# Relative attention: the bias of far tiles folded into one side, the band added by GpSimd, totals inverted by GpSimd

**Profile.** One profiled execution on the slowest core, in us unless ns is written; L12 is line 12 of the kernel. 1 busy time (PEld: TensorE's weight loads), 2 busy tenths in 40 slices (PEclk: granted clock), 3 DMA queues, 4 the chain that ended last, 5 costly groups with the idle time before them and its releaser, 6 DMA issues. The chain is left out here.

```text
span 5494.2 us, 62604 instructions
## 1 busy us (share of the span) xinstructions
PE 3906.9 (71%) x18005; PEld 1650.2 (30%) x18005; DVE 3454.3 (63%) x6653; ACT 3022.9 (55%) x3182; POOL 1794.1 (33%) x1565
## 2 busy tenths in 40 slices
PE   4425656456564277787678786579899999999997
PEld 2213443334343022221122222332233333333332
DVE  4417777677876456675466673200487878877876
ACT  1003555535655145677356575224577777777775
POOL 0024555435654345678356686000100000000000
PEclk9767877677776567799577798789999999999998
DMA  4641221311212233320332410240100000000000
GB/s 166 208 171 57 72 101 42 114 55 69 87 58 103 79 81 91 97 69 11 84 95 59 116 33 28 107 155 23 39 7 17 17 7 18 18 17 6 18 7 31
DMA packets 232731, 361.39 MB, mean 66 GB/s; under 512 B 51904, under 2 KB 173300, under 8 KB 222164
## 3 DMA queue, kind: packets, MB, share of 16 engines
q1 hardware_dynamic: 209252, 245.21, 15.0%
q0 software_dynamic: 21520, 111.93, 5.7%
q10 hardware_dynamic: 1632, 0.39, 0.0%
HBM read 227.43 MB, written 129.65 MB: 65 GB/s over the span
## 5 line engine op out<-in xcount | busy, mean ns | idle before, releaser
L1132 POOL TENSOR_TENSOR a_probs<-a_probs,a_FFT 128x1536 f32<-128x1536 f32 (+1 forms) x320 | 944.8, 2965 | 603.4 <-ACT a_probs L1210 603.0
L1339 DVE CUSTOM_DVE_ANT_0 a_trash<-a_max_ps,a_FF 128x512 f32<-128x512 f32 (+3 forms) x1280 | 734.0, 607 | 265.2 <-PE a_max_ps L1249 242.2
L1812 ACT ACTIVATE a_ring<-a_t_ps 128x1024 f32<-128x1024 f32 x512 | 520.0, 1024 | 314.2 <-PE a_t_ps L1866 313.4
L1249 PE MATMUL a_max_ps<-a_kg,a_qg 96*128 96x512 bf16 (+3 forms) x1280 | 481.1, 418 | 274.1 <-DVE a_part_max L1339 157.1
L1859 PE MATMUL a_t_ps<-a_qg,a_kg 64*128 64x512 f32 x2048 | 597.0, 661 | 82.7 <-ACT a_ring L1812 65.3
L1210 ACT ACTIVATE a_probs<-a_t_ps 128x1536 f32<-128x1536 f32 (+1 forms) x320 | 401.1, 1253 | 355.9 <-PE a_t_ps L1270 355.0
L1948 DVE TENSOR_TENSOR a_ring<-a_ring,a_shift 128x2048 f32<-128x2048 f32 x256 | 584.0, 2283 | 2.2 <-ACT a_shift L1817 2.2
L1231 ACT ACTIVATE a_probs<-a_probs 128x2048 f32<-128x2048 f32 (+1 forms) x320 | 525.2, 1650 | 75.9 <-POOL a_probs L1132 47.0
L1934 DVE TENSOR_TENSOR a_m<-a_m,a_ring 128x2048 f32<-128x2048 f32 x192 | 439.4, 2288 | 156.3 <-ACT a_ring L1812 115.1
L1821 ACT ACTIVATE a_ring<-a_ring 128x2048 f32<-128x2048 f32 x256 | 488.4, 1908 | 63.0 <-DVE a_ring L1948 62.8
L1892 PE MATMUL a_pv_ps<-a_ring,a_vg 128*32 128x512 f32 x2048 | 491.9, 600 | 4.8 <-ACT a_ring L1821 4.8
(11 more groups left out here) (280 smaller groups left out, 5808.6 us busy)
## 6 DMA issues: line engine op xcount, KB each, us to landing
a_FFT<-FFK SPq DMA_DIRECT2D x56, 256.0 KB, 2.6
a_qg<-QS SPq DMA_DIRECT2D x32, 384.0 KB, 8.5
a_kg<-KS SPq DMA_DIRECT2D x8, 1536.0 KB, 9.3
a_kg<-KS SPq DMA_DIRECT2D x8, 1152.0 KB, 7.6
XT<-l_ln_xt SPq DMA_DIRECT2D x16, 512.0 KB, 2.6
p_xt<-XT POOLq DMA_DIRECT2D x16, 512.0 KB, 5.3
V<-p_v SPq DMA_DIRECT2D x8, 1024.0 KB, 6.0
a_vg<-V SPq DMA_DIRECT2D x16, 512.0 KB, 8.0
```

Of the source, the lines that this page charges most:

```text
L1132: pool.tensor_tensor(out, out, FFT[:, J:J + 1, c0:CHUNK].broadcast_to([P, GH - HELD, CHUNK - c0]), ALU.subtract).then_inc(t_added[1], 1)
L1249: pe.matmul(max_ps[:, k % 2, 0:w], qg[0:ROWS, u, h, t * P:(t + 1) * P], kg[0:ROWS, u, h, ch * CHUNK:ch * CHUNK + w], start=True, stop=True ...
L1339: dve.tensor_tensor_reduce(trash[:, k % 2, 0:w], max_ps[:, k % 2, 0:w], FF[:, t, ch * CHUNK:ch * CHUNK + w], 1.0, -BIG, ALU.subtract, ALU.max,
L1812: act.activation(ring[:, i % RING, s], t_ps[:, s], ACT.Copy).then_inc(t_copied[s], 1)
```

**Old kernel.**

| | us |
|---|---|
| median of 3 runs (lowest to highest) | 5498.26 (5493.27 to 5498.28) |
| the profiled execution's own time | 5495.85 |
| span in the profile | 5494.2 |
| TensorE busy, weight loads apart | 3906.9 (71%) |
| VectorE busy | 3454.3 (63%) |
| ScalarE busy | 3022.9 (55%) |
| GpSimd busy | 1794.1 (33%) |

**Task.**

```python
seq = jnp.arange(n)
dist = jnp.clip(seq[None, :] - seq[:, None], -MAX_POS, MAX_POS) + MAX_POS   # MAX_POS = 10
bias = conv[:, dist]                                                        # conv: (8, 21)
attn = jax.nn.softmax(dots + bias[None], axis=-1)
out = jnp.einsum('bhij,bhjd->bhid', attn, v)
```

**Modification.** The constant of one far side is taken off all scores of a query row, which the softmax doesn't see: in the first two query chunks of 512 the side after the diagonal becomes zero, in the last two the side before it. Key tiles that lie wholly on that side, 40 of 64 for each two heads, have no product of depth 12 left. The band is no longer a TensorE product: GpSimd adds it to the scores in the SBUF ring, for 176 key tiles in all, after ScalarE's copy and before VectorE's maximum. The totals are inverted by GpSimd's power with exponent -1, in place of ln and exp on ScalarE; VectorE's Newton step stays. `bias_operands` makes ten patterns of constants where it made six.

```diff
-STEP0, NSTEP = 1, 6
+NSTEP = 5
...
-            pool.affine_select(out=near_before[:], in_=near_before[:], compare_op=ALU.is_gt, fill=0.0, base=STEP0,
+            pool.affine_select(out=side[:, 0], in_=side[:, 0], compare_op=ALU.is_gt, fill=0.0, base=1,
                                pattern=[[-1, NSTEP]], channel_multiplier=1).then_inc(masks, 1)
-            pool.affine_select(out=near_after[:], in_=near_after[:], compare_op=ALU.is_gt, fill=0.0, base=-STEP0,
+            pool.affine_select(out=side[:, 1], in_=side[:, 1], compare_op=ALU.is_gt, fill=0.0, base=0,
                                pattern=[[1, NSTEP]], channel_multiplier=-1).then_inc(masks, 1)
+            pool.affine_select(out=same[:, 0], in_=same[:, 0], compare_op=ALU.not_equal, fill=1.0, base=1,
+                               pattern=[[-1, NSTEP]], channel_multiplier=1).then_inc(masks, 1)
+            pool.affine_select(out=same[:, 1], in_=same[:, 1], compare_op=ALU.not_equal, fill=1.0, base=0,
+                               pattern=[[-1, NSTEP]], channel_multiplier=1).then_inc(masks, 1)
...
+            first, last = cb[0:4, :, 0], cb[0:4, :, NREL - 1]
+            dve.tensor_tensor(left[:, 0], first, last, ALU.subtract).then_inc(split, 1)
+            dve.tensor_scalar(left[:, 1], last, -1.0, None, ALU.mult).then_inc(split, 1)
+            dve.tensor_tensor(left[:, 2], last, first, ALU.subtract).then_inc(split, 1)
+            dve.tensor_scalar(left[:, 3], first, -1.0, None, ALU.mult).then_inc(split, 1)
             dve.wait_ge(split, 4)
-            dve.wait_ge(masks, 2)
-            over = lambda a: a[:].rearrange("t (a w) -> t a w", a=1).broadcast_to([4, NH, NSTEP])
-            part = lambda i, r: cb_parts[0:4, i, :, r:r + 1].broadcast_to([4, NH, NSTEP])
+            split3(dve, split, 4, left[:], parts[:, 0], parts[:, 1], parts[:, 2], rest[:])
+            dve.wait_ge(split, 8)
+            dve.wait_ge(masks, 4)
+            over = lambda mask, v: mask[:, v].rearrange("t (a w) -> t a w", a=1).broadcast_to([4, NH, NSTEP])
+            part = lambda i, n: parts[:, i, n].rearrange("t (h a) -> t h a", a=1).broadcast_to([4, NH, NSTEP])
             for i in range(3):
-                if i:
-                    dve.wait_ge(far_done, i)
-                dve.tensor_tensor(far_half[:], over(near_before), part(i, 0), ALU.mult).then_inc(far_half_done, 1)
-                dve.tensor_tensor(far[:, i], over(near_after), part(i, NREL - 1), ALU.mult).then_inc(far_half_done, 1)
-                dve.wait_ge(far_half_done, 2 * i + 2)
-                dve.tensor_tensor(far[:, i], far[:, i], far_half[:], ALU.add).then_inc(far_done, 1)
+                for v in range(2):
+                    if i:
+                        dve.wait_ge(far_done, 2 * i - 1 + v)
+                    dve.tensor_tensor(far_half[:, v], over(side, v), part(i, 2 * v), ALU.mult).then_inc(far_half_done, 1)
+                    dve.tensor_tensor(far[:, i, :, v], over(same, v), part(i, 2 * v + 1), ALU.mult).then_inc(far_half_done, 1)
+                    dve.wait_ge(far_half_done, 4 * i + 2 * v + 2)
+                    dve.tensor_tensor(far[:, i, :, v], far[:, i, :, v], far_half[:, v], ALU.add).then_inc(far_done, 1)
...
+        def band_of(q4, J):
+            q0 = q4 * CHUNK
+            return max(J * P - BAND, q0), min(J * P + P + BAND, q0 + CHUNK)
+        near = lambda q4, J: 4 * q4 - 1 <= J <= 4 * q4 + 4
+        near_to = lambda q4, J: sum(near(q4, n) for n in range(J + 1))
+        bands_to = lambda u, J: sum(near_to(n % 4, NT - 1) for n in range(u)) + near_to(u % 4, J)
+        def far_step(q4, J):
+            if q4 < 2:
+                return max(J - 4 * q4, -1) + 1 if J <= 4 * q4 + 3 else None
+            return NSTEP + min(J - 4 * q4, 4) if J >= 4 * q4 else None
...
+            pool.memset(minus[:], -1.0).then_inc(filled, 1)
             pool.dma_start(bias_row[:], b_out.rearrange("(a n) -> a n", a=1).broadcast_to([P, D])).then_inc(b_loaded, 16)
+            pool.wait_ge(filled, 5)
             pool.wait_ge(far_loaded, 4 * 16)
             pool.tensor_copy(xk[:], far[:].rearrange("p g (d a) -> p g d a", a=1).broadcast_to([P, 2, NX, P])).then_inc(far_wide, 1)
             pool.wait_ge(b_loaded, 16)
             pool.tensor_tensor(X[:], X[:], bias_row[:].rearrange("p (a n) -> p a n", a=1).broadcast_to([P, NB * NT, D]), ALU.add).then_inc(biased, 1)
+            pool.wait_ge(fixed_loaded, 13 * 16)
+            def add_band(i, s):
+                u, j = divmod(i, PAIRS)
+                q4, J = u % 4, 2 * j + s
+                if not near(q4, J):
+                    return
+                lo, hi = band_of(q4, J)
+                piece = ring[:, i % RING, s].rearrange("p (h q) -> p h q", h=2)[:, :, lo - q4 * CHUNK:hi - q4 * CHUNK]
+                pool.wait_ge(t_copied[s], i + 1)
+                hold(pool, c)
+                pool.tensor_tensor(piece, piece, bk[:, 2 * heads(u):2 * heads(u) + 2, lo - J * P + BAND:hi - J * P + BAND], ALU.add).then_inc(banded, 1)
+            def invert_totals(u):
+                pool.wait_ge(total_copied, 2 * u + 2)
+                after(pool, y_set, u)
+                hold(pool, c)
+                pool.tensor_tensor(recip[:], total[:], minus[:].broadcast_to([P, CHUNK]), ALU.pow).then_inc(recip_set, 1)
+            for i in range(NI + 24):
+                for u in units_at(i, 20):
+                    invert_totals(u)
+                if i < NI:
+                    add_band(i, 0)
+                    add_band(i, 1)
...
-            def invert_totals(u):
+            def copy_totals(u):
                 if u == 0:
-                    act.wait_ge(filled, 4)
+                    act.wait_ge(filled, 5)
                 act.wait_ge(pv_done, PAIRS * (u + 1))
                 after(act, y_set, u)
                 for h in range(2):
                     act.activation(total[64 * h:64 * h + 32], pv_ps[64 * h + 32:64 * h + 64, u % 2], ACT.Copy).then_inc(total_copied, 1)
-                act.wait_ge(total_copied, 2 * u + 2)
-                act.activation(recip[:], total[:], ACT.Ln).then_inc(log_done, 1)
-                act.wait_ge(log_done, u + 1)
-                act.activation(recip[:], recip[:], ACT.Exp, scale=-1.0).then_inc(recip_set, 1)
...
-                near = list(pieces(J * P - BAND, J * P + P + BAND, q4 * CHUNK, (q4 + 1) * CHUNK))
-                out = lambda h, a=0, b=CHUNK: t_ps[:, s, h * CHUNK + a:h * CHUNK + b]
+                step = far_step(q4, J)
+                out = lambda h: t_ps[:, s, h * CHUNK:(h + 1) * CHUNK]
                 for h in range(2):
-                    pe.matmul(out(h), kg[own(h), g % 2, J * P:(J + 1) * P], qg[own(h), u % 2, :], start=True, stop=False)
-                for h in range(2):
-                    for lo, hi in near:
-                        off, q0 = J * P - BAND, q4 * CHUNK
-                        pe.matmul(out(h, lo - q0, hi - q0), c.ident[:], bk[:, 2 * p + h, lo - off:hi - off], start=False, stop=False)
-                for h in range(2):
-                    r, step = row(2 * p + h), min(max(J - 4 * q4, -1), 4) + 1
-                    last = pe.matmul(out(h), xk[r:r + XR, (2 * p + h) // 4, step, :], xq[r:r + XR, :], start=False, stop=True)
+                    last = pe.matmul(out(h), kg[own(h), g % 2, J * P:(J + 1) * P], qg[own(h), u % 2, :], start=True, stop=step is None)
+                if step is not None:
+                    for h in range(2):
+                        r = row(2 * p + h)
+                        last = pe.matmul(out(h), xk[r:r + XR, (2 * p + h) // 4, step, :], xq[r:r + XR, :], start=False, stop=True)
...
                     dve.wait_ge(t_copied[s], i + 1)
+                after(dve, banded, bands_to(u, 2 * j + 1))
```

More of the change, by code:

```diff
@@ L1602, in bias_operands @@
         cb = sb("b_cb", [P, NH, NREL])
-        cb_rest = sb("b_cb_rest", [P, NH, NREL])
-        cb_parts = sb("b_cb_parts", [P, 3, NH, NREL], BF16)
+        left = sb("b_left", [4, 4, NH])
+        rest = sb("b_rest", [4, 4, NH])
+        parts = sb("b_parts", [4, 3, 4, NH], BF16)
         band = sb("b_band", [P, NH, BW])
         tile_of = sb("b_tile_of", [4, CHUNK], BF16)
[L1607 to L1610, removed]
+        side = sb("b_side", [4, 2, NSTEP])
+        same = sb("b_same", [4, 2, NSTEP])
+        far_half = sb("b_far_half", [4, 2, NH, NSTEP], BF16)
+        far = sb("b_far", [4, 3, NH, 2, NSTEP], BF16)
         loaded, ext_steps, ext_stored, band_loaded, band_done, filled, masks, split, far_half_done, far_done, stored = (
@@ L1620, in _ @@
             sp.dma_start(EXT, ext[:].rearrange("p h l -> p (h l)")).then_inc(ext_stored, 16)
-            sp.wait_ge(masks, 3)
+            sp.wait_ge(masks, 5)
             sp.dma_start(TO, tile_of[:]).then_inc(stored, 16)
@@ L1627, in _ @@
                                  ap=[[NH * L - 1, P], [L, NH], [1, BW]])).then_inc(band_loaded, 16)
-            sp.wait_ge(far_done, 3)
+            sp.wait_ge(far_done, 6)
             for n in range(3):
```

(29 more changed lines are left out.)

**Forecast.** TensorE was taken to bound the kernel before, with VectorE a second floor after: 45 us per unit with its waits, 1440 us for a stage of about 1590, saving 150 to 165 us; predicted 5335 us, range 5250 to 5440.

**Effect.** Change in run time: +44.7%.

The changed kernel takes 7956.51 us (median of 4 runs, 7949.94 to 7968.07) against 5495.77 us before: a ratio of 1.4468, 95% interval 1.4435 to 1.4502. It is 2461 us slower; 5335 us had been predicted.

What follows compares the result with a forecast made beforehand.

Steps and rivals of the forecast that it cites:

- the price of the power: GpSimd's inversion of the totals over 512 elements: no row priced it; estimated at two to four times an addition's 1.1 us, 2 to 5 us.
- strongest way to the other side: Power takes some 15 us, VectorE and bands behind it stand 11 us more per unit; kernel 5560 us; slower 0.13.
- The 300 us off TensorE and off ScalarE's block: Work and waits removed from the stage, of which 150 to 165 us were expected to be saved.
- 210 us of removed products: TensorE: 176 key tiles lose the band product, about 110 us; 320 lose the product of depth 12, about 100 us.
- up to 90 us of waits for ScalarE: TensorE waits 3.0 us per unit for a score copy during ScalarE's table loads, ln and exp; removed over 32 units.
- the second floor: VectorE doesn't become lighter: 40 us of each unit, 1280 us, beside TensorE's about 1290 us; its waits are added.
- the baseline: The stage before the change: about 1590 us for 32 units, 49.7 us each.
- a little: Band additions on GpSimd, 0.6 us per key tile, delay the maximum of each pair at the diagonal slightly; no size given.

**Why the prediction was wrong.**

**The step that failed was the price of the power.** The prediction had no row for GpSimd's power over 512 elements of each partition and took two to four times an addition, 2 to 5 us. It takes 82.7 us, 162 ns per element against 2.13 ns for an addition of a large tile: 76 times. It is the main cause of the measured outcome. VectorE waited 81.4 us per unit, 2604 us over 32 units, where it had waited 2.7 us per unit for ScalarE's ln and exp, 86 us in all. The difference, 2518 us, is more than the whole 2461 us. With ScalarE's inversion put back alone the kernel took 5456.42 us; with the power as the only change it took 8004.04 us; with the power of half the columns, 6652.06 us.

**Why nothing hides it.** The prediction's strongest way to the other side, with a chance of 0.13 for slower, had the mechanism: VectorE, and the bands behind the power in GpSimd's queue, stand still. It gave the power 15 us and the kernel 5560 us, by 51 to 52 us per unit. (Its sum is off too: 11 us more on the prediction's own 45 us are 56 us per unit, about 5700 us.) Of the two that stand still VectorE is enough: with the power as the only change GpSimd had no bands, and the loss was there. VectorE works its list in order, so the shift of the next pair waits behind the normalization; ScalarE's exponentials and TensorE's products follow. Sixteen powers that no engine waited for, 1320 us of them, cost the kernel before only 0.29%, so contention is not the reason. Even with a normalization placed later, a power of 82.7 us per unit would exceed the 48.8 us that a unit took before, and GpSimd would set the pace; that wasn't run.

**The 300 us off TensorE and off ScalarE's block.** The prediction counted 210 us of removed products and up to 90 us of waits for ScalarE (TensorE's products waited 65.3 us there in all; the 3.0 us that it read were a weight load's, and the product behind it waited 2.07), and expected 150 to 165 us of the 300 to arrive, VectorE being the second floor at 45 us per unit. With an addition in the power's place, as the nearest to a cheap inversion, the stage ran at 45.4 us per unit (nine units in 408.9 us by the starts of the maximum's reduction), as forecast (38.8 us of it busy time of VectorE and 6.6 us its waits, where the sum had 40 and 5), but the kernel gained 107 us. The term that was mis-sized is the baseline: 49.7 us per unit was the stage's 1590 us over 32 with its filling and draining. By the same starts the kernel before ran at 48.8 us (nine units in 439.1 us), and 32 x 3.4 us is 109 us. That VectorE is the second floor isn't shown: it was busy 86% of the stretch and TensorE 85%, neither of them full, and no run made VectorE lighter.

**What the parts gave.** The prediction held the 210 us of removed products to be nearly all on the path. With ScalarE's inversion in place, dropping 320 products of depth 12, about 100 us of TensorE's work, gained about 25 us (5467.75 us against 5495.68, ratio 0.9954). With the band moved to GpSimd too, another 110 us of TensorE's work, the gain was about 46 us by the ratio (0.9916), and the intervals of the two overlap. Two things went against the gain. TensorE came earlier to the block of ln and exp and waited longer there: 30 waits of 4.1 us on average (122.7 us in all) with both parts, 96.3 us in all with the dropped products alone, where the kernel before had 30 of 2.2 us (65.3 us). And its granted clock fell further behind that wait. Over the 7 us behind it the clock was at 0.61 on average with both parts and never stayed full; before, it stayed full in every second unit and was at 0.76 in the others. At one such place the score products of two key tiles took 3.79 us in place of 1.99. Over 1200 us in the middle of the stage the mean granted clock was 0.92 with both parts, against 0.98 before. How many of the missing us are the clock's, how many the waits' and how many VectorE's isn't separated by a run.

**The band on GpSimd.** The prediction put 0.6 us on each addition, on an idle engine. Alone, 292 elements took 0.76 us; beside VectorE's subtraction 2.57 us. It had started inside the subtraction and ended 0.61 us after it, so most of the 2.57 us reads as waiting for its turn. The subtraction, started while the addition before was running, took 2.65 us in place of 2.28. The Trainium skill, "GPSIMD Engine Reference", Key points, says that GpSimd shares its SBUF interfaces with VectorE, with contention when VectorE has two SBUF inputs; these times agree, VectorE's subtraction and maximum being of that kind. The 176 additions took 170.9 us in the changed kernel, not 110, and VectorE's running maxima waited for them 46 times, 56 us in all. That is a cost that the prediction called "a little", but small beside the loss of 2461 us.

**What to carry to other kernels.**

An operation for which no row has a price isn't priced by a neighbour on the same engine: before it goes on a path that an in-order engine waits on, bound it from above too, and ask at what price the change turns over (here an estimated 5 us: the 1.8 us that an addition in its place took and the 3.3 us per unit that this kernel gained). Per-unit times are taken from one start to the next in the steady part, not from the stage's length over its units. And work taken off the busiest engine need not arrive as time: here, with ScalarE's inversion left in place, 210 us of it brought 46. The lighter engine may only come earlier to a wait that stays, and for TensorE a longer wait in one piece can mean a lower granted clock behind it.

**What the runs showed of the hardware.**

- GpSimd's power on fp32 takes 82.7 us for 128x512 and 41.9 us for 128x256, and 82.6 us for a constant operand: 159 ns per column (element of a partition) and about 1 us fixed.
- Beside VectorE's work on two SBUF tiles an addition on GpSimd and a power behave differently. With additions the two engines seem to take turns: an addition of 0.76 us took 2.57 us and ended 0.61 us after the subtraction inside which it had started; a subtraction that started during an addition took 2.65 us in place of 2.28, and in the changed kernel a maximum took 2.79 us in place of 2.29. A power of 82.6 us, which reads SBUF too, let VectorE's subtractions run inside it at 2310 ns each in place of 2283.
- Behind a wait of 4.24 us TensorE's granted clock was at half for most of the next 7 us (mean 0.57). In the kernel before it was at 0.76 behind a wait of 2.07 us and stayed at 1.00 behind one of 1.25 us.
